# Float32 probabilities as TensorE weights in the second attention

## The chip, the cores and the metric

The kernel runs on one core of one Trainium2 chip. The metric is the device time of one execution in microseconds, as the median of three runs.

## The reference

Two transformer layers run one after the other; the change is in the attention of the second one, with 4 batches of 256 tokens, 16 heads and 8 elements per head:

```python
q = (query @ Wq + bq).reshape(B, S, H, Dk).transpose(0, 2, 1, 3)
k = (key @ Wk + bk).reshape(B, S, H, Dk).transpose(0, 2, 1, 3)
v = (value @ Wv + bv).reshape(B, S, H, Dk).transpose(0, 2, 1, 3)
scores = jnp.einsum('bhqd,bhkd->bhqk', q, k) / jnp.sqrt(jnp.float32(Dk))
attn = jax.nn.softmax(scores, axis=-1)
out = jnp.einsum('bhqk,bhkd->bhqd', attn, v)
...
x = x + _L1_xattn_ref(_layernorm(x, axis=-1), ctx_1024, ctx_1024, ...)
x = x + _L1_ffn_ref(_layernorm(x, axis=-1), ...)
```

## The kernel before

The second attention goes through 64 heads (16 in each of 4 batches), two to a slot `n`. TensorE computes the scores once for the row maxima (L574, ahead of the rest) and once transposed, with the maxima folded in (L655). ScalarE takes the exponential of the transposed scores twice, to float32 (L890) and to float16 (L893); GpSimd (L403) or VectorE (L1215) subtracts the two for the low float16 part. Two slots later TensorE takes 128x128 blocks of the high and the low part as weights and multiplies them with the values (L676, L677), which lie in memory as a high part, a column of ones and a low part. Semaphores set the order: the exponential waits for the scores, the subtraction for both exponentials, the products for the subtraction. VectorE divides by the row sums per half batch, and the projection, the normalisation and the feed-forward layer of a finished batch run between the heads of the next.

Of the kernel before, what the change touches and what calls it, by code (L numbers as in the profile page):

```python
# [6 lines left out]
F16 = mybir.dt.float16  # L7
BF16 = mybir.dt.bfloat16
U32 = mybir.dt.uint32
ALU = mybir.AluOpType  # L10
# [4 lines left out]
P = 128  # L15
# [9 lines left out]
def build(nc, x, ctx_in, WK0, WV0, WQ0, Wg, W1, b1, W2, b2,  # L25
# [13 lines left out]
    QPART = [0, 0, 0, 1, 1, 2]  # L39
    KPART = [0, 1, 2, 0, 1, 0]  # L40
    HG = NH // 2
    VW = 2 * DK + 1
    NSELF = 3
    PV_BANK = (6, 3)

# [21 lines left out]
    with ExitStack() as es:  # L67
        def sb(name, shape, dt=F32):
            return es.enter_context(nc.sbuf_tensor(name, shape, dt))

        def sem(name):
            return es.enter_context(nc.semaphore(name))
# [62 lines left out]
        q_st = w1_raw[:].rearrange("p e f -> p (e f)").bitcast(BF16).rearrange("p (g n) -> p g n", g=NG)  # L135
        v1 = sb("v1", [P, NT, NH, DK])

        v_parts = w2_raw[:].rearrange("p c d -> p (c d)").bitcast(F16)[:, 0:NT * NH * VW].rearrange("p (t h w) -> p t h w", t=NT, h=NH)
        nm = sb("nm", [P, QT, NH])
        nmr = sb("nmr", [P, QT, NH])  # L140
        nmp = sb("nmp", [P, QT, NH, 3], BF16)
        nmT = sb("nmT", [3 * NH, S], BF16)

        pT = area[:, 0:4 * QT * S].rearrange("p (m n) -> p m n", m=4)
        pT_hi = area[:, 4 * QT * S:7 * QT * S].bitcast(F16).rearrange("p (m n) -> p m n", m=6)
        pT_lo = area[:, 7 * QT * S:10 * QT * S].bitcast(F16).rearrange("p (m n) -> p m n", m=6)
        rinv = sb("rinv", [P, QT, HG])
        o_sum = sb("o_sum", [P, QT, HG, DK])
        o1 = sb("o1", [P, QT, NH, DK])
        o1T = sb("o1T", [P, S])  # L150
        x2bo = x1
# [12 lines left out]
        def score_bank(w):  # L164
            first = QT * NG
            return 6 + w % 2 if w < first else (w - first) % 3

        def vector_splits(n, j):
            return j == 0 and (n < 2 or n >= (B - 1) * NG - 2 or n % 4 == 3)

        def low_done(n, j, vector):
            return sum(vector_splits(k, i) == vector for k in range(n + 1) for i in range(2) if (k, i) <= (n, j))

        def ffn_bank(b, i):
            return i if b == B - 1 else 7
# [5 lines left out]
        def half_of(t, h):  # L181
# [27 lines left out]
        p_z, a_gelu, a_hhi, v_hhi, v_hlo, p_o2, v_o2 = [sem(n) for n in ("p_z", "a_gelu", "a_hhi", "v_hhi", "v_hlo", "p_o2", "v_o2")]  # L209
        p_x3T, a_x3T, p_q1, v_q1, g_x2bo = sem("p_x3T"), sem("a_x3T"), sem("p_q1"), sem("v_q1"), sem("g_x2bo")  # L210
        p_s1, v_max, v_nm, p_nm, a_nm = sem("p_s1"), sem("v_max"), sem("v_nm"), sem("p_nm"), sem("a_nm")
        p_s2, a_exp, a_phi, v_plo, g_plo, p_pv, v_o1, p_o1T, v_o1T = [sem(n) for n in
                                                                        ("p_s2", "a_exp", "a_phi", "v_plo", "g_plo", "p_pv", "v_o1", "p_o1T", "v_o1T")]
        a_absv, g_absv, v_vscale = sem("a_absv"), sem("g_absv"), sem("v_vscale")
        p_pr, v_x3, g_x3b = sem("p_pr"), sem("v_x3"), sem("g_x3b")
        v_xn4, p_x4T, a_x4T, v_x4s = sem("v_xn4"), sem("p_x4T"), sem("a_x4T"), sem("v_x4s")
# [11 lines left out]
        def col(i, n=1):  # L228
            return sc[:, i:i + n]
# [72 lines left out]
        def _(pool):  # L302
            done = [0]

            def own(ins):
                done[0] += 1
                ins.then_inc(g_self, 1)
                pool.wait_ge(g_self, done[0])
# [78 lines left out]
                query_rest(0, i)  # L387

            pool.wait_ge(g_w2, E)
            nc.gpsimd.memset(v_parts[:, :, :, DK:DK + 1], 1.0)  # L390
            pool.wait_ge(v_vscale, 1)
            own(nc.gpsimd.tensor_scalar(v1[:], v1[:], col(SV), None, ALU.mult))
            own(nc.gpsimd.tensor_copy(v_parts[:, :, :, 0:DK], v1[:]))
            nc.gpsimd.tensor_tensor(v_parts[:, :, :, DK + 1:VW], v1[:], v_parts[:, :, :, 0:DK], ALU.subtract).then_inc(g_vpart, 1)
            residual(0)
            power(5)
            for n in SLOTS:
                b, step = divmod(n, NG)
                for j in range(2):
                    if n < B * NG and not vector_splits(n, j):  # L400
                        m = 2 * n + j
                        pool.wait_ge(a_phi, m + 1)
                        nc.gpsimd.tensor_tensor(pT_lo[:, m % 6, :], pT[:, m % 4, :], pT_hi[:, m % 6, :], ALU.subtract).then_inc(g_plo, 1)  # L403
                if step == 4 and 1 <= b <= B:
                    power(5 + b)
                    if b > 1:
                        pool.wait_ge(v_y, b - 1)
                    nc.gpsimd.tensor_tensor(x3b[:], x3[:], wide[:, 2:3, :].to_broadcast((P, QT, D)), ALU.add).then_inc(g_x3b, 1)
                if n < 2:
                    query_rest(1, n)  # L410
                if n == NG:
                    residual(1)
# [3 lines left out]
        def _(pe):  # L416
# [226 lines left out]
            def scores_T(n, j):  # L643
                b, g = divmod(n, NG)
                if g == j == 0:
                    pe.wait_ge(d_mr[b], 16)
                m = 2 * n + j
                if m == 0:
                    pe.wait_ge(d_kone, 32)
                    pe.wait_ge(v_o2, 2 * E)  # L650
                if m >= 2:
                    pe.wait_ge(a_phi, m - 1)
                for kt in range(QT):
                    k = k_st[0:KFULL, 2 * g + j, b * S + kt * P:b * S + (kt + 1) * P]
                    ins = mm(bank[:, 4 + j, kt * S:(kt + 1) * S], k, q_st[0:KFULL, g, b * S:(b + 1) * S], start=True, stop=True)  # L655
                ins.then_inc(p_s2, 1)

            def values(n, j):
                b, g = divmod(n, NG)
                head, m = 2 * g + j, 2 * n + j  # L660
                group, hd = divmod(head, HG)
                if m == 0:
                    pe.wait_ge(g_vpart, 1)
                    pe.wait_ge(a_x3T, 2)
                if b and hd == 0:
                    pe.wait_ge(v_o1, 2 * b - 1) if group == 0 else pe.wait_ge(v_x3, b)
                if vector_splits(n, j):
                    pe.wait_ge(v_plo, low_done(n, j, True))
                else:
                    pe.wait_ge(g_plo, low_done(n, j, False))  # L670
                for qt in range(QT):
                    o = bank[:, PV_BANK[group], (qt * HG + hd) * VW:(qt * HG + hd + 1) * VW]
                    for kt in range(QT):
                        at, v = slice(kt * S + qt * P, kt * S + (qt + 1) * P), v_parts[:, QT * b + kt, head, :]
                        begin, end = hd == qt == kt == 0, hd == HG - 1 and qt == kt == QT - 1
                        mm(o, pT_hi[:, m % 6, at], v, start=begin, stop=False)  # L676
                        ins = mm(o[:, 0:DK + 1], pT_lo[:, m % 6, at], v[:, 0:DK + 1], start=False, stop=end)  # L677
                ins.then_inc(p_pv, 1)

            def rest(b, step):  # L680
# [73 lines left out]
        def _(act):  # L754
# [128 lines left out]
            def probs(n):  # L883
                for j in range(2):
                    m = 2 * n + j
                    act.wait_ge(p_s2, m + 1)
                    if n >= 2:
                        vector = vector_splits(n - 2, j)
                        act.wait_ge(v_plo if vector else g_plo, low_done(n - 2, j, vector))
                    fn(pT[:, m % 4, :], bank[:, 4 + j, :], ACT.Exp).then_inc(a_exp, 1)  # L890
                    if n >= 3:
                        act.wait_ge(p_pv, m - 5)
                    fn(pT_hi[:, m % 6, :], bank[:, 4 + j, :], ACT.Exp).then_inc(a_phi, 1)  # L893

            def rest(b, step):
                if step == 6:
# [31 lines left out]
        def _(dve):  # L928
# [273 lines left out]
            def divide(b, g):  # L1202
                o = bank[:, PV_BANK[g], 0:QT * HG * VW].rearrange("p (q h w) -> p q h w", q=QT, w=VW)
                dve.wait_ge(p_pv, NH * b + HG * (g + 1))
                if b:
                    dve.wait_ge(p_o1T, b)
                own(cp(o_sum[:], o[:, :, :, DK + 1:VW]))
                nc.vector.reciprocal(rinv[:], o[:, :, :, DK])
                own(tt(o_sum[:], o[:, :, :, 0:DK], o_sum[:], ALU.add))
                stt(o1[:, :, g * HG:(g + 1) * HG, :], o_sum[:], col(DV),  # L1210
                    rinv[:].rearrange("p q (h a) -> p q h a", a=1).to_broadcast((P, QT, HG, DK)), ALU.mult, ALU.mult).then_inc(v_o1, 1)

            def low_probs(m):
                dve.wait_ge(a_phi, m + 1)
                tt(pT_lo[:, m % 6, :], pT[:, m % 4, :], pT_hi[:, m % 6, :], ALU.subtract).then_inc(v_plo, 1)  # L1215

            def rest(b, step):
                if step == 7:
# [38 lines left out]
            for n in SLOTS:  # L1257
                b, step = divmod(n, NG)
                if n == 0:
                    queries(1)  # L1260
                if b >= 2 and step < 3:
                    rest(b - 2, NG + step)
                if 1 <= b <= B:
                    rest(b - 1, step)
                if n < N and step == NG - 1:
                    divide(b, 0)
                for u in BESIDE[n]:
                    maxima(u)
                for j in range(2):
                    if n < N and vector_splits(n, j):  # L1270
                        low_probs(2 * n + j)
                if b >= 2 and step < 3:
                    late(b - 2, NG + step)
                if 1 <= b <= B:
                    late(b - 1, step)
# [21 lines left out]
```

## Time and profile before

| | |
|---|---|
| time, median of 3 runs (lowest to highest) | 298.22 us (297.68 to 299.03) |
| span of the profiled execution | 296.5 us |
| PE busy / PE weight loads busy | 218.6 us (74%) / 157.3 us (53%) |
| VectorE busy | 231.1 us (78%) |
| ScalarE busy | 185.3 us (62%) |
| GpSimd busy | 145.8 us (49%) |
| chain that ended last, by engine | PE 21%, DVE 14%, POOL 8%, issue 8%, DMA 5%, ACT 4% |

The span is that of one execution taken by the hardware profiler; its parts are read from the trace. Busy times of PE and of its weight loads overlap, and a row of a group gives the number of instructions, the time and the shapes. [...]

### The profile page before, as it was taken

The numbers are of one execution on the slowest core, as the hardware profiler recorded it, in microseconds if no ns is written. First come the engines' busy times: TensorE is split into PE (matmuls) and PEld (weight loads), VectorE is DVE, ScalarE is ACT, GpSimd is POOL, SyncE is SP. The second block draws the span as 40 slices with busy tenths as digits, with TensorE's granted clock in tenths as the row PEclk, the third lists the DMA queues.
The fourth block names the chain that finished last, engine by engine and source line by source line (L and its number), as shares of the span: only waits on it lengthen the run. The fifth ranks groups of instructions, "written<-read, shape, count | busy, mean of one in ns | idle before, by whom it ended". The sixth has DMA issues, their size and how long they took to land.

```text
span 296.5 us, 5548 instructions
## 1 busy us (share of the span) xinstructions
PE 218.6 (74%) x2026; PEld 157.3 (53%) x2026; DVE 231.1 (78%) x483; ACT 185.3 (62%) x325; POOL 145.8 (49%) x126
## 2 busy tenths in 40 slices
PE   2629770995986989998799738739868976885826
PEld 2317540863653666765577614427656764674715
DVE  0988861979999998998999995937978788577350
ACT  3253960587672896868788306856957987888302
POOL 1870103869998000398900011764987687446110
PEclk9969996588797999999999975655575895586577
DMA  6994000000000454000800000170000000000000
GB/s 179 319 280 109 3 0 0 0 3 0 0 3 0 153 93 75 2 0 2 153 10 2 1 6 0 55 109 6 0 2 8 2 19 9 0 20 0 3 18 18
DMA packets 11650, 12.34 MB, mean 42 GB/s; under 512 B 844, under 2 KB 8506, under 8 KB 11626
## 3 DMA queue, kind: packets, MB, share of 16 engines
q1 hardware_dynamic: 11626, 12.02, 16.5%
q8 instruction: 15, 0.25, 0.3%
q14 instruction: 9, 0.07, 0.1%
HBM read 9.72 MB, written 2.20 MB: 40 GB/s over the span
## 4 chain that ended last, share of the span: by engine, by line
PE 21%; DVE 14%; POOL 8%; issue 8%; DMA 5%; ACT 4%; SPq 1%; POOLq 0%; DVEq 0%; ACTq 0%
PE bank L574 4%; DMA w_raw<-q_scr 4%; DVE nm L1133 3%; PE bank L655 3%; PE bank L715 3%; DVE xn L952 2%; DMA q_scr<-part 2%; POOL fw_t L368 1%; POOL fw L369 1%; DVE acc L1113 1%; SPq L283 1%; DVE area L1215 1%; ACT area L890 1%; POOL area L403 1%; ACT area L893 1%
## 5 line engine op out<-in xcount | busy, mean ns | idle before, releaser
L403 POOL TENSOR_TENSOR area<-area 128x512 f16<-128x512 f32 x47 | 55.1, 1190 | 32.0 <-ACT area L893 32.0
L1104 DVE SCALAR_TENSOR_TENSOR area<-area,sc 128x512 f16<-128x512 f32 x64 | 62.3, 994 | 4.8 <-ACT area L805 4.1
L816 ACT ACTIVATE area<-bank,cols,sc 128x512 f32<-128x512 f32 x64 | 49.4, 774 | 25.0 <-PE bank L501 15.1
L516 PE MATMUL bank<-w_hi,area 128*128 128x128 f16 (+1 forms) x256 | 49.2, 227 | 8.4 <-DVE area L1104 8.3
L1133 DVE TENSOR_REDUCE nm<-bank 128x2 f32<-128x512 f32 x64 | 41.7, 683 | 12.4 <-PE bank L574 12.4
L890 ACT ACTIVATE area<-bank 128x512 f32<-128x512 f32 x64 | 39.5, 617 | 15.1 <-PE bank L655 10.7
L517 PE MATMUL bank<-w_lo,area 128*128 128x128 f16 (+1 forms) x256 | 48.7, 226 | 0.0
L518 PE MATMUL bank<-w_hi,area 128*128 128x128 f16 (+1 forms) x256 | 48.7, 226 | 0.0
L313 POOL TENSOR_TENSOR rstd<-vps,minus_half 128x4 f32<-128x4 f32 (+1 forms) x10 | 10.1, 1014 | 77.4 <-DVE vps L946 70.2
L893 ACT ACTIVATE area<-bank 128x512 f16<-128x512 f32 x64 | 39.6, 619 | 0.0
L574 PE MATMUL bank<-k_st,w_raw 96*128 96x256 bf16 x128 | 30.3, 337 | 9.7 <-DVE nm L1133 6.2
L516 PEld LDWEIGHTS bank<-w_hi,area 128*128 128x128 f16 x256 | 26.0, 102 | 21.1 <-issue 10.6
L655 PE MATMUL bank<-w_raw,k_st 102*128 102x256 bf16 x128 | 34.4, 364 | 3.4 <-ACT area L893 3.1
L805 ACT ACTIVATE area<-area,sc 128x512 f16<-128x512 f32 x51 | 36.0, 712 | 0.0
L517 PEld LDWEIGHTS bank<-w_lo,area 128*128 128x128 f16 x256 | 26.0, 102 | 6.0 <-issue 1.1
L499 PE MATMUL bank<-x2T_hi,w_hi 128*128 128x512 f16 x64 | 25.5, 398 | 3.6 <-DVE w_lo L994 3.5
L676 PE MATMUL bank<-w_raw,area 128*128 128x17 f16 x256 | 23.0, 182 | 5.1 <-DVE area L1215 5.1
L518 PEld LDWEIGHTS bank<-w_hi,area 128*128 128x128 f16 x256 | 26.0, 102 | 0.0
L676 PEld LDWEIGHTS bank<-w_raw,area 128*128 128x128 f16 x256 | 21.3, 109 | 8.8 <-DVE area L1215 6.1
L501 PE MATMUL bank<-x2T_hi,w_lo 128*128 128x512 f16 x64 | 25.5, 399 | 0.0
L500 PE MATMUL bank<-x2T_lo,w_hi 128*128 128x512 f16 x64 | 25.5, 399 | 0.0
L677 PE MATMUL bank<-w_raw,area 128*128 128x9 f16 x256 | 20.6, 168 | 0.0
(193 smaller groups left out, 458.1 us busy)
## 6 DMA issues: line engine op xcount, KB each, us to landing
w_raw<-in_L_ffn_W SPq DMA_DIRECT2D x1, 2048.0 KB, 9.2
k_st<-k_scr SPq DMA_DIRECT2D x12, 128.0 KB
w_raw<-q_scr SPq DMA_DIRECT2D x12, 128.0 KB, 4.3
k_scr<-part SPq DMA_DIRECT2D x1, 768.0 KB, 3.6
q_scr<-part SPq DMA_DIRECT2D x2, 384.0 KB, 2.8
ctx_sb<-in_ctx SPq DMA_DIRECT2D x1, 512.0 KB, 4.2
x_sb<-in_x SPq DMA_DIRECT2D x1, 512.0 KB, 5.5
fw<-in_L_ffn_W SPq DMA_DIRECT2D x2, 256.0 KB, 3.3
```

The costliest lines, as they stand in the source:

```text
L403: nc.gpsimd.tensor_tensor(pT_lo[:, m % 6, :], pT[:, m % 4, :], pT_hi[:, m % 6, :], ALU.subtract).then_inc(g_plo, 1)
L516: mm(o, h_hi[:, par, c, tok], hi, start=(c == 0 and t == 0), stop=False)
L517: mm(o, h_hi[:, par, c, tok], lo, start=False, stop=False)
L518: ins = mm(o, h_lo[:, par, c, tok], hi, start=False, stop=(c == FC - 1 and t == HT - 1))
L574: ins = mm(bank[:, score_bank(w), j * S:(j + 1) * S], q, k_st[0:KROWS, 2 * g + j, b * S:(b + 1) * S], start=True, stop=True)
L655: ins = mm(bank[:, 4 + j, kt * S:(kt + 1) * S], k, q_st[0:KFULL, g, b * S:(b + 1) * S], start=True, stop=True)
L676: mm(o, pT_hi[:, m % 6, at], v, start=begin, stop=False)
L816: fn(h_raw[:, c, :], bank[:, c, :], ACT.Gelu, scale=col(DESC), bias=cols[:, bass.ds(R_B1 + e * FC + c, 1)]).then_inc(a_gelu, 1)
L890: fn(pT[:, m % 4, :], bank[:, 4 + j, :], ACT.Exp).then_inc(a_exp, 1)
L893: fn(pT_hi[:, m % 6, :], bank[:, 4 + j, :], ACT.Exp).then_inc(a_phi, 1)
L1104: stt(h_lo[:, par, c, :], h_raw[:, c, :], col(SH), h_hi[:, par, c, :], ALU.mult, ALU.subtract).then_inc(v_hlo, 1)
L1133: red(nm[:, qt, 2 * g:2 * g + 2], bank[:, score_bank(w), :].rearrange("p (j k) -> p j k", j=2), AX.X, ALU.max, negate=True).then_inc(v_max, 1)
```

## The change

The values are kept in float32 with one column of ones (9 columns per head), the probabilities only in float32, in eight buffers. One float32 matmul takes the place of the pair of float16 matmuls, the second exponential and all subtractions go, and the division reads its numerator from PSUM directly. The four buffers of probabilities become eight, so the exponential now waits for the products of eight heads before.

```diff
-    VW = 2 * DK + 1
+    VW = DK + 1
...
-        v_parts = w2_raw[:].rearrange("p c d -> p (c d)").bitcast(F16)[:, 0:NT * NH * VW].rearrange("p (t h w) -> p t h w", t=NT, h=NH)
+        v_full = sb("v_full", [P, NT, NH, VW])
...
-        pT = area[:, 0:4 * QT * S].rearrange("p (m n) -> p m n", m=4)
-        pT_hi = area[:, 4 * QT * S:7 * QT * S].bitcast(F16).rearrange("p (m n) -> p m n", m=6)
-        pT_lo = area[:, 7 * QT * S:10 * QT * S].bitcast(F16).rearrange("p (m n) -> p m n", m=6)
+        pT = area[:, 0:8 * QT * S].rearrange("p (m n) -> p m n", m=8)
...
             for n in SLOTS:
                 b, step = divmod(n, NG)
-                for j in range(2):
-                    if n < B * NG and not vector_splits(n, j):
-                        m = 2 * n + j
-                        pool.wait_ge(a_phi, m + 1)
-                        nc.gpsimd.tensor_tensor(pT_lo[:, m % 6, :], pT[:, m % 4, :], pT_hi[:, m % 6, :], ALU.subtract).then_inc(g_plo, 1)
...
                 if m >= 2:
-                    pe.wait_ge(a_phi, m - 1)
+                    pe.wait_ge(a_exp, m - 1)
...
-                if vector_splits(n, j):
-                    pe.wait_ge(v_plo, low_done(n, j, True))
-                else:
-                    pe.wait_ge(g_plo, low_done(n, j, False))
+                pe.wait_ge(a_exp, m + 1)
                 for qt in range(QT):
                     o = bank[:, PV_BANK[group], (qt * HG + hd) * VW:(qt * HG + hd + 1) * VW]
                     for kt in range(QT):
-                        at, v = slice(kt * S + qt * P, kt * S + (qt + 1) * P), v_parts[:, QT * b + kt, head, :]
                         begin, end = hd == qt == kt == 0, hd == HG - 1 and qt == kt == QT - 1
-                        mm(o, pT_hi[:, m % 6, at], v, start=begin, stop=False)
-                        ins = mm(o[:, 0:DK + 1], pT_lo[:, m % 6, at], v[:, 0:DK + 1], start=False, stop=end)
+                        ins = mm(o, pT[:, m % 8, kt * S + qt * P:kt * S + (qt + 1) * P], v_full[:, QT * b + kt, head, :],
+                                 start=begin, stop=end)
...
                     act.wait_ge(p_s2, m + 1)
-                    if n >= 2:
-                        vector = vector_splits(n - 2, j)
-                        act.wait_ge(v_plo if vector else g_plo, low_done(n - 2, j, vector))
-                    fn(pT[:, m % 4, :], bank[:, 4 + j, :], ACT.Exp).then_inc(a_exp, 1)
-                    if n >= 3:
-                        act.wait_ge(p_pv, m - 5)
-                    fn(pT_hi[:, m % 6, :], bank[:, 4 + j, :], ACT.Exp).then_inc(a_phi, 1)
+                    if m >= 8:
+                        act.wait_ge(p_pv, m - 7)
+                    fn(pT[:, m % 8, :], bank[:, 4 + j, :], ACT.Exp).then_inc(a_exp, 1)
...
-                own(cp(o_sum[:], o[:, :, :, DK + 1:VW]))
-                nc.vector.reciprocal(rinv[:], o[:, :, :, DK])
-                own(tt(o_sum[:], o[:, :, :, 0:DK], o_sum[:], ALU.add))
-                stt(o1[:, :, g * HG:(g + 1) * HG, :], o_sum[:], col(DV),
+                if 2 * b + g:
+                    dve.wait_ge(v_o1, 2 * b + g)
+                own(nc.vector.reciprocal(rinv[:], o[:, :, :, DK]))
+                stt(o1[:, :, g * HG:(g + 1) * HG, :], o[:, :, :, 0:DK], col(DV),
...
-            def low_probs(m):
-                dve.wait_ge(a_phi, m + 1)
-                tt(pT_lo[:, m % 6, :], pT[:, m % 4, :], pT_hi[:, m % 6, :], ALU.subtract).then_inc(v_plo, 1)
```

## Rows read from the trace of the kernel before

**Rows 1.** Timeline of TensorE from 205 us: start, duration, engine, line.

```profile
205.53 0.22 PE L676 MATMUL bank<-w_raw,area 128*128 128x17 f16 x1
...
205.77 0.17 PE L677 MATMUL bank<-w_raw,area 128*128 128x9 f16 x1
...
206.60 0.22 PE L676 MATMUL bank<-w_raw,area 128*128 128x17 f16 x1
```

**Rows 2.** One line's instructions, L590, the router's products: durations in ns, starts in us.

```profile
L590 PEld LDWEIGHTS bank<-cols,xnT x16: 333/333/338, 53.1 to 56.3; 128*128 128x128 f32 x16
L590 PE MATMUL bank<-cols,xnT x16: 222/361/362, 53.3 to 56.4; 128*128 128x8 f32 x16
```

**Rows 3.** Stretches: bounds, length, busy us of each engine, granted clock, DMA; then a sum.

```profile
54.00:55.00 1.00, 1.00 (x6) 1.00 (x6) 1.00 (x2) 1.00 (x3) 1.00 (x2) 0.50 0.00 0
...
205.00:210.00 5.00, 5.00 (x58) 3.70 (x57) 4.58 (x9) 5.00 (x10) 4.07 (x4) 0.50 0.00 0
...
sum 126.50, PE 89.44 PEld 67.22 DVE 87.07 ACT 78.23 POOL 65.48; mean PE 3.58 PEld 2.69 DVE 3.48 ACT 3.13 POOL 2.62
```

More of the change, by code:

```diff
@@ L142, in build @@
         nmT = sb("nmT", [3 * NH, S], BF16)
-        pT = area[:, 0:4 * QT * S].rearrange("p (m n) -> p m n", m=4)
-        pT_hi = area[:, 4 * QT * S:7 * QT * S].bitcast(F16).rearrange("p (m n) -> p m n", m=6)
-        pT_lo = area[:, 7 * QT * S:10 * QT * S].bitcast(F16).rearrange("p (m n) -> p m n", m=6)
+        pT = area[:, 0:8 * QT * S].rearrange("p (m n) -> p m n", m=8)
         rinv = sb("rinv", [P, QT, HG])
-        o_sum = sb("o_sum", [P, QT, HG, DK])
         o1 = sb("o1", [P, QT, NH, DK])
@@ L166, in score_bank @@
             return 6 + w % 2 if w < first else (w - first) % 3
[L168 to L172, printed above, removed]
         def ffn_bank(b, i):
@@ L211, in build @@
         p_s1, v_max, v_nm, p_nm, a_nm = sem("p_s1"), sem("v_max"), sem("v_nm"), sem("p_nm"), sem("a_nm")
-        p_s2, a_exp, a_phi, v_plo, g_plo, p_pv, v_o1, p_o1T, v_o1T = [sem(n) for n in
-                                                                        ("p_s2", "a_exp", "a_phi", "v_plo", "g_plo", "p_pv", "v_o1", "p_o1T", "v_o1T")]
+        p_s2, a_exp, p_pv, v_o1, p_o1T, v_o1T = [sem(n) for n in ("p_s2", "a_exp", "p_pv", "v_o1", "p_o1T", "v_o1T")]
         a_absv, g_absv, v_vscale = sem("a_absv"), sem("g_absv"), sem("v_vscale")
@@ L389, in _ @@
             pool.wait_ge(g_w2, E)
-            nc.gpsimd.memset(v_parts[:, :, :, DK:DK + 1], 1.0)
+            nc.gpsimd.memset(v_full[:, :, :, DK:DK + 1], 1.0)
             pool.wait_ge(v_vscale, 1)
-            own(nc.gpsimd.tensor_scalar(v1[:], v1[:], col(SV), None, ALU.mult))
-            own(nc.gpsimd.tensor_copy(v_parts[:, :, :, 0:DK], v1[:]))
-            nc.gpsimd.tensor_tensor(v_parts[:, :, :, DK + 1:VW], v1[:], v_parts[:, :, :, 0:DK], ALU.subtract).then_inc(g_vpart, 1)
+            nc.gpsimd.tensor_scalar(v_full[:, :, :, 0:DK], v1[:], col(SV), None, ALU.mult).then_inc(g_vpart, 1)
             residual(0)
@@ L1268, in _ @@
                     maxima(u)
-                for j in range(2):
-                    if n < N and vector_splits(n, j):
-                        low_probs(2 * n + j)
                 if b >= 2 and step < 3:
```

## The prediction

> In the second attention one head now passes every 1.07 us where TensorE is busy all the time, and the products with the values take little of that: its eight float16 weight loads and multiplies run from 205.53 to 205.94 us, one about every 27 ns [rows 1]. The rest of the period is the two score products.
>
> [...]
## The result and the profile after

The kernel takes 366.86 us (median of 4 runs, 366.06 to 367.9) against 298.62 us (297.68 to 300.38): the ratio is 1.228, 95% interval 1.222 to 1.234, which is 68 us more. The profiled execution took 366.13 us, its span is 364.2 us.

The page's busy times of the kernel after (engine, busy us, share of the span, instructions) show what grew and what shrank:

```profile
PE 307.5 (84%) x2026; PEld 251.1 (69%) x2026; DVE 201.9 (55%) x450; ACT 157.9 (43%) x261; POOL 87.0 (24%) x77
```

TensorE went from 218.6 to 307.5 us with the same 2026 recorded matmuls; the other three were relieved, GpSimd the most, from 145.8 to 87.0 us. The source asks for half as many matmuls with the values, 256 (four for each of 64 heads) instead of 512, but the trace records 512 loads and 512 multiplies for these 256 (L655 x512 below), two of each for one float32 matmul. Before, the 512 float16 ones were recorded as 512 (L676 and L677, x256 each). The router's eight float32 matmuls show the same, with x16 in [rows 2].

The timeline of the kernel after around one head (start, duration, engine, line), which answers to [rows 1]. The change moved the lines of the source: here L655 is the products with the values (it was the transposed scores), L638 the transposed scores, L557 the scores for the maxima and L868 the exponential:

```profile
206.69 0.63 PE L638 MATMUL bank<-w_raw,k_st 102*128 102x256 bf16 x2
206.90 1.83 PEld L655 LDWEIGHTS bank<-v_full,area 128*128 128x128 f32 x8
207.11 1.72 PE L655 MATMUL bank<-v_full,area 128*128 128x9 f32 x8
207.36 0.60 ACT L868 ACTIVATE area<-bank 128x512 f32<-128x512 f32 x1 [2.20 <-PE bank L638]
208.47 0.32 PEld L557 LDWEIGHTS bank<-k_st,w_raw 96*128 96x128 bf16 x2
208.68 0.59 PE L557 MATMUL bank<-k_st,w_raw 96*128 96x256 bf16 x2
208.85 0.36 PEld L638 LDWEIGHTS bank<-w_raw,k_st 102*128 102x128 bf16 x2
209.06 0.63 PE L638 MATMUL bank<-w_raw,k_st 102*128 102x256 bf16 x2
209.27 0.98 PEld L655 LDWEIGHTS bank<-v_full,area 128*128 128x128 f32 x4
...
209.49 0.86 PE L655 MATMUL bank<-v_full,area 128*128 128x9 f32 x4
```

From one head's products to the next (207.11 to 209.49) pass 2.38 us, where it was 1.07 us in [rows 1]; both heads have one pair of score matmuls for the maxima beside their own. The products hold TensorE from 207.11 to 208.68, 1.57 us. Their first load, at 206.90, still lies under the scores' multiply. And ScalarE, which was busy for all of the stretch from 205 to 210 us before, now waits 2.20 us for the scores.

The same line's instructions, all together (durations in ns, starts in us), beside which the router's products of [rows 2] can be held:

```profile
L655 PEld LDWEIGHTS bank<-v_full,area x512: 333/333/337, 188.3 to 345.6; 128*128 128x128 f32 x171
L655 PE MATMUL bank<-v_full,area x512: 222/362/362, 188.5 to 345.7; 128*128 128x9 f32 x171
```

A load lasts 333 ns, as the router's did. Eight of them take 1.83 us from the first start to the last end, so they start (1.83 - 0.333) / 7 = 0.214 us apart: they overlap by a third, and the durations added up count that time twice.

Two stretches of the kernel after (bounds, length, busy us of PE, PEld, DVE, ACT and POOL, granted clock, DMA share, GB/s), which answer to [rows 3]:

```profile
190.00:245.00 55.00, 55.00 (x279) 50.61 (x278) 18.41 (x40) 14.03 (x24) 2.48 (x3) 0.50 0.13 23
245.00:350.00 105.00, 105.00 (x519) 98.49 (x519) 21.84 (x58) 28.35 (x54) 2.81 (x4) 0.50 0.02 4
```

For 160 us, from 190 to 350 us, TensorE is busy without a break, and its granted clock, given as a share of full speed, is 0.50 throughout; from 84 to 176 us of the same execution it is 1.00. VectorE and ScalarE are busy for a quarter of that time. The chain of waits says the same: 46% of the span is TensorE, 22% line 655 alone.

The stretch from 185 to 277 us in both kernels, first before and then after:

```profile
185.00:277.00 92.00, 69.23 (x787) 53.42 (x788) 70.16 (x133) 70.38 (x141) 61.89 (x55) 0.64 0.10 19
185.00:277.00 92.00, 91.49 (x457) 82.88 (x458) 31.92 (x66) 25.18 (x45) 4.94 (x5) 0.51 0.08 15
```

The kernel before does nearly all of its products with the values in this stretch; TensorE is idle for 23 of the 92 us, and its mean granted clock is 0.64. In the kernel after it is idle for 0.5 us, at a mean clock of 0.51.

### The profile page after: what moved, and what is told of

It is laid out like the page before. It is cut to its first block, busy times and chain, and to the rows that moved or that the text cites. A ratio compares the mean times of both kernels' runs of the same rounds, so it can differ in the third digit from the quotient of the medians.

```text
span 364.2 us, 5399 instructions
## 1 busy us (share of the span) xinstructions
PE 307.5 (84%) x2026; PEld 251.1 (69%) x2026; DVE 201.9 (55%) x450; ACT 157.9 (43%) x261; POOL 87.0 (24%) x77
## 4 chain that ended last, share of the span: by engine, by line
PE 46%; issue 9%; DVE 5%; POOL 5%; DMA 2%; ACT 1%; SPq 1%; POOLq 0%; ACTq 0%; DVEq 0%
PE bank L655 22%; PE bank L638 7%; PE bank L557 6%; PE bank L694 3%; DVE nm L1108 2%; DMA w_raw<-q_scr 1%; POOL fw_t L358 1%; POOL fw L359 1%; DVE acc L1088 1%; PE bank L668 1%; PE bank L482 1%; PE bank L484 1%; PE bank L483 1%; PE bank L500 1%; PE bank L499 1%
## 5 line engine op out<-in xcount | busy, mean ns | idle before, releaser
L655 PEld LDWEIGHTS bank<-v_full,area 128*128 128x128 f32 x512 | 116.9, 333 | 3.9
L655 PE MATMUL bank<-v_full,area 128*128 128x9 f32 x512 | 109.8, 345 | 0.0
L868 ACT ACTIVATE area<-bank 128x512 f32<-128x512 f32 x64 | 38.3, 598 | 93.6 <-PE bank L638 93.5
L1079 DVE SCALAR_TENSOR_TENSOR area<-area,sc 128x512 f16<-128x512 f32 x64 | 59.2, 946 | 6.8 <-ACT area L784 6.1
L499 PE MATMUL bank<-w_hi,area 128*128 128x128 f16 (+1 forms) x256 | 48.2, 224 | 9.6 <-DVE area L1079 9.5
L501 PE MATMUL bank<-w_hi,area 128*128 128x128 f16 (+1 forms) x256 | 47.8, 223 | 0.0
L638 PE MATMUL bank<-w_raw,k_st 102*128 102x256 bf16 x128 | 39.4, 412 | 0.0
L557 PE MATMUL bank<-k_st,w_raw 96*128 96x256 bf16 x128 | 32.6, 361 | 6.9 <-DVE nm L1108 5.8
L482 PE MATMUL bank<-x2T_hi,w_hi 128*128 128x512 f16 x64 | 25.4, 396 | 3.5 <-DVE w_lo L969 3.3
L557 PEld LDWEIGHTS bank<-k_st,w_raw 96*128 96x128 bf16 x128 | 15.3, 146 | 12.3 <-DVE nm L1108 8.2
L638 PEld LDWEIGHTS bank<-w_raw,k_st 102*128 102x128 bf16 x128 | 19.1, 162 | 5.4 <-issue 0.4
L404 PE MATMUL bank<-ident,xn 128*128 128x128 f32 x24 | 5.7, 382 | 18.7 <-DVE xn L927 18.7
```

The source lines that it names most:

```text
L482: mm(bank[:, c, :], hi, half_of(x2T_hi, h), start=True, stop=False)
L499: mm(o, h_hi[:, par, c, tok], hi, start=(c == 0 and t == 0), stop=False)
L501: ins = mm(o, h_lo[:, par, c, tok], hi, start=False, stop=(c == FC - 1 and t == HT - 1))
L557: ins = mm(bank[:, score_bank(w), j * S:(j + 1) * S], q, k_st[0:KROWS, 2 * g + j, b * S:(b + 1) * S], start=True, stop=True)
L655: ins = mm(o, pT[:, m % 8, kt * S + qt * P:kt * S + (qt + 1) * P], v_full[:, QT * b + kt, head, :], start=begin, stop=end)
L868: fn(pT[:, m % 8, :], bank[:, 4 + j, :], ACT.Exp).then_inc(a_exp, 1)
```

## The experiments

All three start from the changed kernel; each alters only the products with the values and what they read.

**Float16 weights.**

```diff
-        v_full = sb("v_full", [P, NT, NH, VW])
+        v_full = sb("v_full", [P, NT, NH, VW], F16)
...
-        pT = area[:, 0:8 * QT * S].rearrange("p (m n) -> p m n", m=8)
+        pT = area[:, 0:4 * QT * S].bitcast(F16).rearrange("p (m n) -> p m n", m=8)
```

> The changed kernel with one edit: probabilities and values are stored as float16, and one float16 multiply per block stays (the low part of both is left out). All else of the change stays: one exponential, no subtraction, eight buffers, nine columns. Theory (the whole loss is the float32 weights): a head's products take about 0.1 us instead of 1.51 us, TensorE is no longer busy without a break, and the kernel ends at 280 to 297 us, at or below the 298.6 us of before. Rival (the loss comes from what else was changed, as the wait for the buffers of eight heads before, or the division that waits for the one before): well over 310 us with idle time of ScalarE or VectorE before those waits.

Measured: 279.42 us (278.23 to 281.98), just below the expected range; ratio to the kernel before 0.940 (0.930 to 0.949). The timeline of this kernel at one head, and the stretch around it:

```profile
203.18 0.64 PE L638 MATMUL bank<-w_raw,k_st 102*128 102x256 bf16 x2
203.39 0.42 PEld L655 LDWEIGHTS bank<-v_full,area 128*128 128x128 f16 x4
203.60 0.29 PE L655 MATMUL bank<-v_full,area 128*128 128x9 f16 x4
203.73 0.13 PEld L557 LDWEIGHTS bank<-k_st,w_raw 96*128 96x128 bf16 x2
203.76 0.59 PE L557 MATMUL bank<-k_st,w_raw 96*128 96x256 bf16 x2
...
200.00:210.00 10.00, 9.04 (x71) 6.67 (x72) 7.15 (x12) 4.57 (x8) 0.00 (x0) 0.50 0.02 4
```

The four products hold TensorE from 203.60 to 203.76, 0.16 us (about 0.1 expected) instead of 1.57 us, at the same granted clock of 0.50. So the float32 form costs 366.9 - 279.4 = 87 us, more than the whole loss of 68 us; what else the change took away (with the low part) is worth 19 us. TensorE is busy for 56.3 of the 70 us from 190 to 260 us and no longer without a break. The rival falls: with the waits for buffers and for the division before unchanged, the exponential stands waiting for scores (23.0 us in all) and for no buffer, and the division for the products that it divides (6.2 us). Both operands became float16 here; which of them has the price is told by the next run.

**Narrow weights.**

```diff
-                        ins = mm(o, pT[:, m % 8, kt * S + qt * P:kt * S + (qt + 1) * P], v_full[:, QT * b + kt, head, :],
+                        ins = mm(o[0:P // 2], pT[:, m % 8, kt * S + qt * P:kt * S + qt * P + P // 2], v_full[:, QT * b + kt, head, :],
```

> The changed kernel with float32 weights of 64 instead of 128 columns in the products with the values: half of the queries are left out, the number of loads and multiplies stays 512 each, nine columns move. Theory (the time of a pass is the load, by the number of weight columns): a pass takes 0.107 instead of 0.213 us at a granted clock of 0.50, a head's products 0.75 instead of 1.51 us, and 64 heads save 48 us: 310 to 325 us. Rival (a float32 pass has a price of its own, whatever it loads): 0.213 us a pass and 367 us.

Measured: 335.39 us, one run: 31 us less than the changed kernel, and 10 us above the expected range. Its timeline at one head:

```profile
212.73 0.63 PE L638 MATMUL bank<-w_raw,k_st 102*128 102x256 bf16 x2
...
213.29 0.93 PEld L655 LDWEIGHTS bank<-v_full,area 128*64 128x64 f32 x8 [0.41 <-issue]
213.30 0.92 PE L655 MATMUL bank<-v_full,area 128*64 128x9 f32 x7
```

And the line's instructions, whose load takes a median of 227 ns instead of 333 ns:

```profile
L655 PEld LDWEIGHTS bank<-v_full,area x512: 181/227/232, 188.3 to 315.5; 128*64 128x64 f32 x171
...
its engine sat idle before it (us, times) until:
  issue: 25.4, 62
```

The starts lie (0.93 - 0.227) / 7 = 0.10 us apart, half of 0.214 us, at the same granted clock of 0.50 and with the same nine columns moving, as the theory of the load says and the rival doesn't. What the expectation missed is the first load: it starts at 213.29, when the scores' multiply is at its end, and no longer under it, and the loading of weights stands idle for 0.41 us before a head's products, 25.4 us in 62 times ("issue": the profile shows nothing that it waited for). The multiplies of the scores run meanwhile. A head's period, from the loads at 211.37 in this kernel to those at 213.29, is 1.92 us, 0.46 us less than 2.38 us; times 64 that is 29 of the 31 us. Why a load of 64 columns does not start ahead as one of 128 does is open.

**Wide columns.**

```diff
-                        ins = mm(o, pT[:, m % 8, kt * S + qt * P:kt * S + (qt + 1) * P], v_full[:, QT * b + kt, head, :],
+                        ins = mm(bank[:, PV_BANK[group], 0:14 * VW], pT[:, m % 8, kt * S + qt * P:kt * S + (qt + 1) * P],
+                                 v_full[:, QT * b + kt, 0:14, :].rearrange("p h w -> p (h w)"),
```

> The changed kernel with the same 128x128 float32 weights and the same number of loads and multiplies, but 126 instead of 9 columns moving in each product with the values (the values of 14 heads, all written to the same 126 columns, so the attention's result is not formed). [...]
Measured: 299.68 us (295.64 to 300.48, 10 runs), ratio to the kernel before 1.003 (0.998 to 1.008), so 67 us less than the changed kernel with fourteen times the columns. TensorE's granted clock, as the mean of a whole execution, was 0.89 to 0.92 in these ten runs, and 0.70 to 0.725 in the four of the changed kernel. Stretches of this kernel:

```profile
190.00:200.00 10.00, 7.91 (x70) 7.32 (x68) 2.18 (x6) 3.91 (x7) 1.32 (x2) 0.99 0.68 120
200.00:210.00 10.00, 9.62 (x73) 8.89 (x74) 5.65 (x10) 3.25 (x6) 0.00 (x0) 0.83 0.02 4
210.00:280.00 70.00, 70.00 (x631) 67.54 (x630) 31.15 (x80) 34.34 (x65) 4.22 (x6) 1.00 0.02 7
```

TensorE is as unbroken as in the changed kernel, but the granted clock is 1.00 from 210 to 280 us. The timeline at one head:

```profile
211.98 0.38 PE L638 MATMUL bank<-w_raw,k_st 102*128 102x256 bf16 x2
212.09 0.97 PEld L655 LDWEIGHTS bank<-v_full,area 128*128 128x128 f32 x8
...
212.20 1.05 PE L655 MATMUL bank<-v_full,area 128*128 128x126 f32 x8
...
213.09 0.27 PE L557 MATMUL bank<-k_st,w_raw 96*128 96x256 bf16 x1
```

The products take from 212.20 to 213.09, 0.89 us for eight passes of 0.11 us each, about half of 0.214 us at twice the clock, and the head's score matmuls take 0.44 us (213.09 to 213.53) instead of 0.81 us (208.68 to 209.49). Both rivals fall: the clock does not stay, and a pass with fourteen times the columns is not longer in proportion to them. That the clock rose because more of TensorE's array was in use is the author's estimate: the run shows the clock beside the number of columns, and not what sets it.

## Why the prediction was right

- *1.71 us for a head's values, 1.47 us more than before, 94 us over 64 heads.* The mechanism was right, the size was off. The first of the eight loads, at 206.90 us, runs under the multiply of the scores before it, so the products hold TensorE for 1.57 us, and a head's period, where both kernels have a granted clock of 0.50, grew from 1.07 to 2.38 us, by 1.31 us; times 64 that is 84 us.
- *About half of TensorE's 37 us of idle time lies before the last head, and 18 us are filled.* A little small: from 185 to 277 us, where the heads run, TensorE was busy 69.2 of 92 us before and 91.5 us after, so 22 us were filled.
- *The clock stays at 0.50 through most of the loop.* Right: 0.50 from 190 to 350 us, with TensorE busy in all of it. The prediction left out what follows for the scores: from 185 to 277 us the mean granted clock was 0.64 before, and it is now 0.51. The two kinds of score matmul after 185 us took 60.6 us instead of 52.7 us by their durations added up, 8 us more, though these overlap.
- *The sum, 94 - 18 = 76 us more.* The terms as measured are 84 - 22 + 8 = 70 us, against 68 us for the kernels. The forecast was 8 us high through its first two terms; it would have been further off without luck, as the slower scores, which it left out, took back more than half of their excess of 14 us.
- *The way to the other side: unbroken work lifts the clock to full, and the kernel ends near 293 us.* Unbroken work alone did not lift it: 160 us of it with nine columns stayed at 0.50. What a full clock would give was nearly right: with 126 columns behind each load, at a clock of 1.00, the kernel took 299.7 us and was level with the kernel before.
- *The relief of the other engines is off the path.* Right for this kernel, where ScalarE waits for scores. It is not without worth: with float16 weights, where TensorE is not busy all the time, the change's other parts together with the missing low half of the products were worth 19 us (279.4 against 298.4 us). How much of this is the second exponential, the subtraction or the halved number of multiplies was not told apart.

## What to carry to other kernels

When the operand with few columns streams and the large one is the weights, the type of the weights can set the price: here, at a granted clock of 0.50, one float32 block cost ten times a float16 block (1.57 against 0.16 us for four), so two float16 parts with a subtraction on other engines were far cheaper than one float32 part. Look in the trace for the same form elsewhere, however small (16 instructions of the router gave the price of 512), and take its start-to-start distance and not its busy time (here 0.214 us against loads of 333 ns). A busy share of 100% does not mean a full clock (here it was 0.50 for 160 us of unbroken work): read the granted clock of the stretch, and what moves through TensorE in it.

## What the runs showed of the hardware

Fourteen times the columns behind each float32 load made the kernel 67 us faster, not slower. At a granted clock of 1.00 a pass with 126 columns takes 0.11 us, where at 0.50 one with 9 columns takes 0.214 us. How little the columns cost beside the load shows at one clock too. In the changed kernel, at 0.50, eight float32 passes with 9 columns (L655) are followed by eight of the feed-forward layer with 128 (L694):

```profile
265.90 1.72 PE L655 MATMUL bank<-v_full,area 128*128 128x9 f32 x8
267.46 2.05 PE L694 MATMUL bank<-fw2T,f_h 128*128 128x128 f32 x8
269.31 0.64 PE L557 MATMUL bank<-k_st,w_raw 96*128 96x256 bf16 x2
```

From the first start of one group to that of the next, the eight thin passes take 1.56 us and the eight wide ones 1.85 us, a fifth more. So most of what the wide columns changed is the clock, with which the passes went from 0.214 to 0.11 us and a head's score matmuls from 0.81 to 0.44 us.

A float32 load of 64 columns halves the distance from one pass to the next (0.10 us). But its first load did not start under the multiply before it, as the first load of 128 columns did: loading stood idle for 0.41 us in each of 62 heads, and a head's period fell by 0.46 us instead of the 0.86 us that halving eight passes of 0.214 us would give. Why it did not start ahead is open.
